# The down product of two row chunks as seven block products in place of eight

## What was changed

The rows of two neighbouring chunks (2m and 2m+1) form the upper and lower blocks of a matrix, the first and last 2048 inner columns its left and right blocks (A11, A12, A21, A22). The down weights are cut likewise into four blocks (inner halves by column halves of 512). The two chunks' down product is then made as Strassen's seven products of 16 matmuls each, 112 matmuls, where before it took 128 for the two chunks. Five of the seven need a sum or difference of two row blocks (128x2048, bf16): one of them is made by VectorE (`row_sum0`), four by GpSimd (`row_sum`). Five sums of weight blocks are made once by GpSimd in the first part (`tile_sums`, 16 times 2560 columns of fp8), beside the two blocks that are used as they are; therefore the down units are made ternary first, 32 of the 96. All seven stand in HBM, 1 MB each, and GpSimd loads each of them anew for every pair of chunks into three buffers (`wb_load`), where before 4 MB were loaded once.

The products no longer run in one stretch per chunk but singly between the gate and up pieces (`products_behind`). Four PSUM banks hold them; ScalarE copies three of the products to SBUF, GpSimd adds two of the copies up, and VectorE combines the rest into the residual sum (`c12`, `c21`, `c22_begin`, `c11`, `c22`), eight passes of 512 columns per pair, where before there were four. The residual input has five buffers in place of four.

```diff
-    if u < 64:
-        return u // 8 % 2, u % 8, u // 16
-    return 2, u - 64, 0
+    if u < 32:
+        return 2, u % 2 * 16 + u // 2, 0
+    v = u - 32
+    return v // 8 % 2, v % 8, v // 16
...
+PLACE = [6, 1, 0, 4, 5, 3, 2]
+DBANK = [3, 3, 2, 0, 2, 0, 1]
+SUM_OF = {0: 0, 3: 1, 4: 2, 5: 3, 6: 4}
+PRODUCT_OF_SUM = [0, 3, 4, 5, 6]
+def products_behind(c, p):
+    if c < 2:
+        return []
+    m = c // 2 - 1
+    if c % 2 == 0:
+        return {0: [(m, 0)], 1: [(m, 1)], 3: [(m, 2)], 5: [(m, 3)]}.get(p, [])
+    if c == NC - 1:
+        return {0: [(m, 4)], 7: [(m, 5), (m, 6)]}.get(p, [])
+    return {0: [(m, 4)], 2: [(m, 5)], 4: [(m, 6)]}.get(p, [])
...
+            def h_T(c):
+                if c >= 2:
+                    e.wait_ge(t_m, 7 * (c // 2 - 1) + 2 + c % 2)
+                    e.wait_ge(p_su, 4 * (c // 2))
+                    e.wait_ge(v_su, c // 2)
+                for j in range(4):
+                    e.wait_ge(v_q2, 4 * c + j + 1)
+                    eng.dma_start(out=hqT[c % 2][:, j * 1024:(j + 1) * 1024].rearrange(
+                        "p (b t) -> p b t", b=8),
+                        in_=hq[:, j * 1024:(j + 1) * 1024], transpose=True
+                    ).then_inc(d_hT[j], 16)
...
+            def tile_sums(k):
+                for u in (2 * k, 2 * k + 1):
+                    ws, wn = unit_done(u)
+                    e.wait_ge(ws, wn)
+                e.wait_ge(d_w8[k % NTU], 32 * (k // NTU))
+                tu, ab = w8tu[k % NTU], w8ab[k % NTU]
+                eng.tensor_tensor(ab[:, 0:1024], tu[:, 1024:2048], tu[:, 0:1024], ALU.subtract,
+                                  saturate=False).then_inc(p_w8, 1)
+                half = tu.rearrange("p (b c) -> p b c", b=4)
+                eng.tensor_tensor(ab[:, 1024:2048].rearrange("p (b c) -> p b c", b=2),
+                                  half[:, 0:4:2, :], half[:, 1:4:2, :], ALU.add,
+                                  saturate=False).then_inc(p_w8, 1)
+                eng.tensor_tensor(ab[:, 2048:2560], tu[:, 0:512], tu[:, 1536:2048], ALU.add,
+                                  saturate=False).then_inc(p_w8, 1)
...
+            def wb_load(n):
+                if n >= 7 * 16:
+                    return
+                if n >= NWB:
+                    e.wait_ge(t_m, n - NWB + 1)
+                eng.dma_start(out=wb[n % NWB][:],
+                              in_=w8_hbm[:, PLACE[n % 7] * 8192:(PLACE[n % 7] + 1) * 8192]
+                              ).then_inc(d_wb[n % NWB], 16)
+            def row_sum(m, j):
+                q = 5 * m + j
+                for i in range(4):
+                    e.wait_ge(d_hT[i], 16 * (2 * m + 2))
+                if q >= NSU:
+                    o = q - NSU
+                    e.wait_ge(t_m, 7 * (o // 5) + PRODUCT_OF_SUM[o % 5] + 1)
+                a11, a12 = hqT[0][:, 0:2048], hqT[0][:, 2048:4096]
+                a21, a22 = hqT[1][:, 0:2048], hqT[1][:, 2048:4096]
+                out = asum[q % NSU][:]
+                if j == 1:
+                    ins = eng.tensor_tensor(out, a11, a22, ALU.add)
+                elif j == 2:
+                    ins = eng.tensor_tensor(out, a21, a22, ALU.add)
+                elif j == 3:
+                    ins = eng.tensor_tensor(out, a12, a22, ALU.subtract)
+                else:
+                    ins = eng.tensor_tensor(out, a21, a11, ALU.subtract)
+                ins.then_inc(p_su, 1)
+            def rsqrt2(c):
                 e.wait_ge(v_ag2, c + 1)
-                e.wait_ge(v_y, c - 1)
+                e.wait_ge(v_y, c)
                 eng.tensor_scalar(rstd2[:, 0:1], bnmvb[:, 1:2], 1e-5, None, ALU.add
                                   ).then_inc(p_rs, 1)
                 e.wait_ge(p_rs, 2 * c + 1)
                 eng.tensor_tensor(rstd2[:, 1:2], rstd2[:, 0:1], CNHALF, ALU.pow
                                   ).then_inc(p_rs, 1)
+            wait_first_part(e)
+            for n in range(NWB):
+                wb_load(n)
+            for m in range(16):
+                wb_load(7 * m + NWB)
+                wb_load(7 * m + 1 + NWB)
+                row_sum(m, 1)
+                wb_load(7 * m + 2 + NWB)
+                row_sum(m, 2)
+                e.wait_ge(s_cp, 3 * m + 2)
+                eng.tensor_tensor(scp[1][:], scp[1][:], scp[0][:], ALU.add).then_inc(p_ef, 1)
+                wb_load(7 * m + 3 + NWB)
+                e.wait_ge(s_cp, 3 * m + 3)
+                e.wait_ge(p_ef, 2 * m + 1)
+                eng.tensor_tensor(scp[2][:], scp[2][:], scp[1][:], ALU.add).then_inc(p_ef, 1)
+                row_sum(m, 3)
+                row_sum(m, 4)
+                wb_load(7 * m + 4 + NWB)
+                wb_load(7 * m + 5 + NWB)
+                wb_load(7 * m + 6 + NWB)
+                rsqrt2(2 * m)
+                rsqrt2(2 * m + 1)
...
-            def down(c):
-                for dh in range(2):
-                    if c == 0:
-                        e.wait_ge(free[4 + dh][0], free[4 + dh][1])
-                    e.wait_ge(v_dn, 2 * (c - 1) + dh + 1)
-                    for kt in range(32):
-                        e.wait_ge(d_hT[kt // 8], 16 * (c + 1))
-                        e.wait_ge(d_wd[kt // 8], 16)
-                        mm = eng.matmul(pd[dh][:], hqT[c % 2][:, kt * 128:(kt + 1) * 128],
-                                        wds[:, kt * D + dh * 512:kt * D + dh * 512 + 512],
-                                        start=(kt == 0), stop=(kt == 31))
-                    mm.then_inc(t_d, 1)
+            def product(m, k):
+                n = 7 * m + k
+                bank = pd[DBANK[k]]
+                if m == 0 and k == 0:
+                    e.wait_ge(v_r1, 64)
+                    e.wait_ge(s_D, 62)
+                    e.wait_ge(s_S, 62)
+                if k == 0:
+                    e.wait_ge(v_dn, 8 * (m - 1) + 4)
+                elif k == 1:
+                    e.wait_ge(s_cp, 3 * m + 1)
+                elif k == 2:
+                    e.wait_ge(v_dn, 8 * (m - 1) + 3)
+                elif k == 3:
+                    e.wait_ge(v_dn, 8 * (m - 1) + 5)
+                elif k == 4:
+                    e.wait_ge(s_cp, 3 * m + 2)
+                elif k == 5:
+                    e.wait_ge(s_cp, 3 * m + 3)
+                else:
+                    e.wait_ge(v_dn, 8 * (m - 1) + 7)
+                if k in SUM_OF:
+                    q = 5 * m + SUM_OF[k]
+                    if k == 0:
+                        e.wait_ge(v_su, m + 1)
+                    else:
+                        e.wait_ge(p_su, 4 * m + SUM_OF[k])
+                    rows = asum[q % NSU][:]
+                else:
+                    rows = hqT[k - 1][:, (k - 1) * 2048:k * 2048]
+                    for j in (2 * (k - 1), 2 * (k - 1) + 1):
+                        e.wait_ge(d_hT[j], 16 * (2 * m + k))
+                e.wait_ge(d_wb[n % NWB], 16 * (n // NWB + 1))
+                for kt in range(16):
+                    mm = eng.matmul(bank[:], rows[:, kt * 128:(kt + 1) * 128],
+                                    wb[n % NWB][:, kt * 512:(kt + 1) * 512],
+                                    start=(kt == 0 and k not in (1, 4, 5)), stop=(kt == 15),
+                                    skip_group_check=True)
+                mm.then_inc(t_m, 1)
...
-                if c > 0:
-                    down(c - 1)
-            down(NC - 1)
+                    for m, k in products_behind(c, p):
+                        product(m, k)
+            for k in range(7):
+                product(15, k)
...
-            def residual(c):
-                e.wait_ge(d_y[c % 2], 16 * (c // 2))
-                for dh in range(2):
-                    e.wait_ge(t_d, 2 * c + dh + 1)
-                    sl = slice(dh * 512, (dh + 1) * 512)
-                    eng.scalar_tensor_tensor(r2t[c % 2][:, sl], pd[dh][:],
-                                             hsc[:, c % 4:c % 4 + 1], s1x[c % 4][:, sl],
-                                             ALU.mult, ALU.add).then_inc(v_dn, 1)
+            def row_sum0(m):
+                q = 5 * m
+                for i in range(4):
+                    e.wait_ge(d_hT[i], 16 * (2 * m + 1))
+                if m > 0:
+                    e.wait_ge(t_m, 7 * (m - 1) + 4)
+                eng.scalar_tensor_tensor(asum[q % NSU][:], hqT[0][:, 0:2048], -1.0,
+                                         hqT[0][:, 2048:4096], ALU.mult, ALU.subtract
+                                         ).then_inc(v_su, 1)
+            def into(c, dh, src, col):
+                sl = slice(dh * 512, (dh + 1) * 512)
+                eng.scalar_tensor_tensor(r2t[c % 2][:, sl], src, hsc[:, col:col + 1],
+                                         s1x[c % NS1][:, sl], ALU.mult, ALU.add
+                                         ).then_inc(v_dn, 1)
+            def c12(m):
+                e.wait_ge(t_m, 7 * m + 2)
+                e.wait_ge(d_y[0], 16 * m)
+                into(2 * m, 1, pd[3][:], 4 + 2 * m % 4)
+            def c21(m):
```

(156 more changed lines are left out.)

63 lines of the change are left out of this document (33 added, 30 removed).

## The program it belongs to

```python
def _weight_quant(w):
    scale = 1.0 / jnp.clip(jnp.mean(jnp.abs(w)), 1e-05)
    wq = jnp.clip(jnp.round(w * scale), -1.0, 1.0) / scale
...
def _act_quant(x):
    scale = 127.0 / jnp.clip(jnp.max(jnp.abs(x), axis=-1, keepdims=True), 1e-05)
    xq = jnp.clip(jnp.round(x * scale), -128.0, 127.0) / scale
...
gate = jax.nn.silu(_bitlinear(x, w_gate))     # w_gate [4096, 1024]
up = _bitlinear(x, w_up)                      # w_up   [4096, 1024]
return _bitlinear(gate * up, w_down)          # w_down [1024, 4096]
...
x = _layernorm(x + attention(x, W_q, W_k, W_v, W_o))
x = _layernorm(x + ffn(x, w_gate, w_up, w_down))
```

## Where the time went without the edit

| | |
|---|---|
| median of 3 runs | 2081.03 us (2077.28 to 2081.13) |
| profiled execution, its own time | 2085.99 us |
| its span on the slowest core (core 3) | 2084.4 us |
| spans of the eight cores | 2059.5 to 2084.4 us |
| TensorE busy | 1970.3 us (95%) |
| VectorE busy | 1084.4 us (52%) |
| ScalarE busy | 815.2 us (39%) |
| GpSimd busy | 155.9 us (7%) |

### One profiled run, no edit

One profiled execution on the slowest core, in us unless ns is written; L12 is line 12 of the kernel. 1 busy time (PEld: TensorE's weight loads), 2 busy tenths in 40 slices (PEclk: granted clock), 3 DMA queues, 4 the chain that ended last, 5 costly groups with the idle time before them and its releaser, 6 DMA issues.

```text
span 2084.4 us, 39569 instructions; the slowest of 8 cores (2059.5 to 2084.4 us)
## 1 busy us (share of the span) xinstructions
PE 1970.3 (95%) x15330; PEld 1077.2 (52%) x15330; DVE 1084.4 (52%) x1604; ACT 815.2 (39%) x1037; POOL 155.9 (7%) x300
## 2 busy tenths in 40 slices
PE   3699999999998789999999999999999999999998
PEld 3477777677766434444444444444444444444443
DVE  0266565777866555444544454445444544454443
ACT  1366666676765433232223222322232223222221
POOL 2011121222211100000000000000000000000000
PEclk9899999999998899999999999999999999999999
DMA  9987996778776534223222222221232123212311
GB/s 132 253 226 238 269 260 179 202 199 224 206 206 206 170 118 110 50 56 68 56 51 59 64 56 51 64 67 48 51 71 62 46 51 76 56 46 51 76 36 51
DMA packets 240791, 237.61 MB, mean 114 GB/s; under 512 B 174432, under 2 KB 203232, under 8 KB 236000
## 3 DMA queue, kind: packets, MB, share of 16 engines
q0 software_dynamic: 47744, 117.45, 22.9%
q1 hardware_dynamic: 192864, 117.64, 21.5%
HBM read 172.13 MB, written 37.75 MB: 101 GB/s over the span
## 4 chain that ended last, share of the span: by engine, by line
PE 86%; DMA 6%; DVE 3%; issue 2%; ACT 2%; another core or an unknown queue 1%; POOL 0%; DVEq 0%; POOLq 0%; SPq 0%; ACTq 0%
PE pd L630 21%; PE pg L618 21%; PE pu L618 21%; PE pb L477 9%; PE pb L490 4%; PE pb L591 3%; DMA wk_sb<-wk 2%; PE pb L524 1%; DMA w_hbm<-p0w 1%; PE pb L618 1%; DMA xTb<-xT 1%; PE pb L567 1%; DMA p0in<-wg 1%; DVE p0w L712 1%
## 5 line engine op out<-in xcount | busy, mean ns | idle before, releaser
L992 ACT ACTIVATE ht<-pg,cons,xsc 128x512 f32<-128x512 f32 x252 | 195.7, 777 | 791.2 <-PE pg L618 791.2
L618 PE MATMUL pg<-wgs,xqT 128*128 128x512 fp8e4 x2016 | 476.2, 379 | 3.3 <-ACT ht L992 1.7
L618 PE MATMUL pu<-wus,xqT 128*128 128x512 fp8e4 x2016 | 476.2, 379 | 0.0
L795 DVE SCALAR_TENSOR_TENSOR ht<-pu,xsc,ht 128x512 f32<-128x512 f32 x252 | 189.1, 751 | 546.5 <-PE pu L618 546.1
L630 PE MATMUL pd<-wds,hqT 128*128 128x512 fp8e4 x2048 | 447.1, 379 | 0.0
L630 PEld LDWEIGHTS pd<-wds,hqT 128*128 128x128 bf16 x2048 | 200.4, 98 | 241.6
L618 PEld LDWEIGHTS pg<-wgs,xqT 128*128 128x128 bf16 x2016 | 197.1, 98 | 241.7 <-issue 4.6
L618 PEld LDWEIGHTS pu<-wus,xqT 128*128 128x128 bf16 x2016 | 197.2, 98 | 237.9
L999 ACT ACTIVATE ht<-ht,cons,hsc 128x1024 f32<-128x1024 f32 x128 | 148.4, 1230 | 130.2 <-DVE hsc L814 130.2
L477 PE MATMUL pb<-xTb,wq_sb 128*128 128x128 bf16 x2048 | 131.1, 229 | 49.2 <-DMA wq_sb<-wq 25.9
L800 DVE TENSOR_REDUCE amp<-ht 128x1 f32<-128x1024 f32 x128 | 156.1, 1220 | 13.7 <-DVE ht L795 0.9
(11 more groups left out here) (103 smaller groups left out, 1595.0 us busy)
## 6 DMA issues: line engine op xcount, KB each, us to landing
x_c<-x SPq DMA_DIRECT2D x32, 512.0 KB, 7.2
s_hbm<-x_c SPq DMA_DIRECT2D x32, 512.0 KB, 6.4
p0in<-wg POOLq DMA_DIRECT2D x32, 512.0 KB, 7.3
p0in<-wu POOLq DMA_DIRECT2D x32, 512.0 KB, 6.4
p0in<-wd POOLq DMA_DIRECT2D x32, 512.0 KB, 5.3
s1x<-s_hbm SPq DMA_DIRECT2D x32, 512.0 KB, 3.3
y<-r2t SPq DMA_DIRECT2D x32, 512.0 KB, 3.0
wgs<-wg POOLq DMA_DIRECT2D x12, 1024.0 KB, 15.4
```

The lines of the kernel that those rows point to most:

```text
L618: mm = eng.matmul(ps[:], xqT[c % 2][:, ic * 128:(ic + 1) * 128], ws[:, co:co + 512], start=(ic == 0), stop=(ic == 7))
L795: eng.scalar_tensor_tensor(hsl, up[:], xsc[:, 2 * (c % 4) + 1:2 * (c % 4) + 2], hsl, ALU.mult, ALU.mult).then_inc(v_h, 1)
L992: eng.activation(ht[c % 2][:, p * 512:(p + 1) * 512], gate[:], AF.Silu, bias=CZERO, scale=xsc[:, 2 * (c % 4):2 * (c % 4) + 1]).then_inc(s_ ...
```

## Measured

The edit cost 2.2% of the run time.

The kernel got slower: 1.0221 times the kernel before, with a 95% interval of 1.0188 to 1.0253. Before took 2080.66 us in the median of these runs, so that is about 2127 us. The ratio compares the three fast executions of the changed kernel (2120.34 to 2129.80 us) and leaves out three more (2152.01 to 2203.34 us), in which the cores of one die ran at a lower clock.

What follows compares the result with a forecast made beforehand. The prediction took TensorE as the limit in the second part. It summed 2081 - 55 (removed matmuls) + 6 (end) + 3 (first part) + 4 (second part) = 2039 us and predicted 2038 us, range 2026 to 2062.

Steps and rivals of the forecast that it cites:

- 256 matmuls less at 0.216 us: Second part: 16 matmuls fewer in each of 16 pairs save 55.3 us, nearly all on the path that sets the end.
- GpSimd's row sums: Second part: four per pair at 6 us each, twice VectorE's time; with two additions some 27 us of GpSimd.
- The weight sums of one tile: First part: 16 tile sums of about 6 us each on GpSimd, which is busy for 31.84 of 160 us.
- 352 matmuls and 76 us: Second part: TensorE's work for a pair of chunks after the change, where it took 83 us before.
- the sums over weight tiles in the first part: First part: GpSimd's tile sums hold back unit loads and may slow VectorE; 0 to 10 us, 3 in the sum.
- late multiplications and transposes: Second part: one coming late after a chunk's end may cost 0 to 1 us a chunk, 4 in the sum.
- the bytes of the loads: Second part: weight blocks of 7 MB a pair at 246 GB/s take 28 us of 76, beside a DMA share of 0.29.
- the waits of the last seven products: Kernel's end: they wait for the last transposes and GpSimd's sums one after another; 4 to 8 us, 6 in the sum.
- The way to the other side that was named: Second part: 18 us row sums make GpSimd the limit, over 83 us a pair, about 2130 us; slower overall had chance 0.05.

## Afterwards

### Why the prediction was wrong

The forecast was 2038 us, faster than before; the kernel came out at 1.022 times the old one, about 2127 us.

**Main cause.** GpSimd's new work is not free beside VectorE, and the new 1 MB loads are not free beside the transposes. The largest single loss is in the first part: while GpSimd adds up weight tiles, VectorE's two-input pass over a tile takes 2616 ns in the mean in place of 1285, the seven iterations from chunk 13 to chunk 20 take 189.3 us in place of 145.4, and with those sums cut to two columns the kernel was 43 us faster (1.0015 times the kernel before). The second is the weight blocks loaded anew for each pair: with them cut to 64 KB the kernel was 37 us faster, and the transposes landed in 3.7 us in place of 7.4. The third is the second product of each pair, which came too early: one gate and up piece later, the kernel was 26 us faster. The last two gains overlap in part.

**What held.** 256 matmuls less at 0.216 us are 55.3 us. With GpSimd's weight sums and row sums and the block loads cut to a small part and the second product one piece later, the middle took 1235.9 us in place of 1288.5, and the kernel 0.9796 times the old one, about 2038 us. GpSimd's row sums, priced at 6 us each, took 4.05 us, and cutting them to 16 columns left the kernel where it was (1.0211, interval 1.0136 to 1.0286, against 1.0221). The weight sums of one tile were priced rightly too: 5.9 us for about 6. (The prediction gave a pair of chunks 352 matmuls and 76 us; 16 pieces and seven products are 368, 79.5 us. Its sum did not use that number.)

**First step that failed: the sums over weight tiles in the first part would cost 0 to 10 us, 3 in the sum.** The second part started 31 us later, and with the sums cut to two columns it started 35 us earlier again. The prediction added GpSimd's time to GpSimd's busy share and only mentioned that VectorE might slow down. VectorE was busy for 111.61 of 160 us there, and its passes over weight tiles read two SBUF tiles, as the sums do. With 19 such passes 1.33 us longer and 19 first passes 0.44 us longer it loses about 34 us of a stretch of 170. TensorE then waits for VectorE's residual, 26.0 us in this stretch in place of 5.3, and its granted clock is 0.89 where it was 0.99. Issuing the loads ahead of the sums took VectorE's wait for loads away, made the pass 3528 ns long and gained nothing: the two engines take turns, and issuing the loads earlier does not change that.

**Second: late multiplications and transposes would cost 0 to 1 us a chunk in the middle, 4 in the sum.** Without the 58.7 us of removed matmuls the middle would be 1229.8 us; it was 1264.4, so 35 us were lost. Two things made them. In 14 of 15 pairs the second product waited 1.0 to 1.4 us for ScalarE's copy of the first, since it lands on the same bank, and the copy stands behind ScalarE's four scale passes (4.6 us) of the chunk's end: the prediction counted the copies as idle ScalarE time and not as a link between two products. And the transposes came late: the prediction divided the bytes of the loads by a rate and found room in the DMA share, but that share is a mean and did not show how late a single transfer lands. TensorE waited 6 to 21 us for them in the middle, by core, with the lower clock after the long waits. The cores' middles were identical before (1288.5 us) and 21 us apart after; with the loads cut to 64 KB they were within 0.2 us again.

**Third: the waits of the last seven products would cost 4 to 8 us at the end, 6 in the sum.** The last products took 47.5 us for 31.1 us of matmuls, up to 62.2 on one core, and the finish after the last matmul grew from 8.8 to 16.0 us. GpSimd's sums made waits of 2.3 and 3.4 us there on the slowest core, near what was expected; the transposes of the last chunk, issued together with the last block loads, made 2 to 21 us by core, and none with the loads cut to 64 KB; and the finish on VectorE was left out altogether. The clock adds to it: on the core that waited 20.6 us the next 16 matmuls took 5.88 us in place of 3.61.

**The way to the other side that was named** was a GpSimd row sum of 18 us that would make GpSimd the limit, for a time of about 2130 us. The row sum took 4.05 us, and GpSimd was busy for only 127 of 480 us; that the measured time came near 2130 us is chance. The Trainium skill, "GPSIMD Engine Reference", section "Engine selection", puts GpSimd at about half VectorE's speed for two inputs; here it is 4050 ns for GpSimd's addition of 128x2048 against 2294 ns for VectorE's scaled subtraction of the same width, 1.77 times. The kernel became slower without any engine being full.

### What to carry to other kernels

Before work is moved to GpSimd, look at what VectorE runs at that time. Here passes with two SBUF inputs, and a fast pass from SBUF to SBUF, took turns with GpSimd's sums, so their times had to be added, not laid side by side. A stream of large loads should be timed against the small transfers that an engine waits for, not against the mean DMA share. And a block product that saves an eighth of the matmuls still has its copies, its order of banks and its last pair, which have nothing to hide behind.

### What the runs showed of the hardware

- Two-input fp8 passes on GpSimd over SBUF doubled the mean of VectorE's two-input pass (1285 to 2616 ns, with more overlap 3528) and stretched a one-input one from 752 to 1194 ns. A pass that met no such sum kept its 1285 ns, one that met a sum took 1.86 to 6.67 us. Passes that read PSUM kept their 684 and 750 ns.
- A transpose of 128x1024 landed in 3.3 us beside light traffic and in 7.4 beside 1 MB loads (medians); a load of 1 MB landed in 6.8 us in the median. In the last stretch a single wait for the transposes reached 28.2 us.
- A wait of 8.37 us was followed by 16 matmuls that took 6.04 us, and one of 1.01 us by 16 that took 3.61. On core 2 the granted clock was 0.54 in the 20 us that held most of a 20.6 us wait.
